# The last steps of the rotation tables move from GpSimd to VectorE, ahead of the key convolution

## What was changed

The loop of GpSimd ends after five doublings (32 columns) and no longer multiplies sinT by the sign. VectorE waits for those five and makes the last two doublings (to 64 and to 128 columns) and the sign before its key convolution. It has nine operations for a doubling where GpSimd has eleven: the product with the cosine and the sum or difference are one scalar_tensor_tensor. The signal "tables" is gone.

```diff
+        POOL_DOUBLINGS = (S // 4).bit_length() - 1
...
                 m = 1
-                while m < S:
+                while m < S // 4:
                     p.add(g.tensor_scalar(m1[:, 0:m], sinT[:, 0:m], C["sin"], None, ALU.mult))
...
                     m *= 2
-                g.tensor_scalar(sinT[:, :], sinT[:, :], C["sign"], None, ALU.mult).then_inc(s["tables"], 1)
+                assert p.n == 2 + 11 * POOL_DOUBLINGS
 
                 pool.wait_ge(K.loads, 16 * (len(K.first) - 2))
...
+                dve.wait_ge(s["loops"], 2 + 11 * POOL_DOUBLINGS)
+                for m in (S // 4, S // 2):
+                    v.add(V.tensor_scalar(m1[:, 0:m], sinT[:, 0:m], C["sin"], None, ALU.mult))
+                    v.add(V.tensor_scalar(m2[:, 0:m], cosT[:, 0:m], C["sin"], None, ALU.mult))
+                    v.add(V.tensor_tensor(out=C["sin2"], in0=C["sin"], in1=C["sin"], op=ALU.mult))
+                    v.add(V.tensor_tensor(out=C["angle_k"], in0=C["sin"], in1=C["cos"], op=ALU.mult))
+                    v.link(V.tensor_tensor(out=C["cos2"], in0=C["cos"], in1=C["cos"], op=ALU.mult))
+                    v.add(V.scalar_tensor_tensor(cosT[:, m:2 * m], cosT[:, 0:m], C["cos"], m1[:, 0:m], ALU.mult, ALU.subtract))
+                    v.link(V.scalar_tensor_tensor(sinT[:, m:2 * m], sinT[:, 0:m], C["cos"], m2[:, 0:m], ALU.mult, ALU.add))
+                    v.add(V.tensor_tensor(out=C["sin"], in0=C["angle_k"], in1=C["angle_k"], op=ALU.add))
+                    v.link(V.tensor_tensor(out=C["cos"], in0=C["cos2"], in1=C["sin2"], op=ALU.subtract))
+                v.link(V.tensor_scalar(sinT[:, :], sinT[:, :], C["sign"], None, ALU.mult))
                 conv(0)
 
-                dve.wait_ge(s["tables"], 1)
                 for c in range(NC):
```

More of the change, by code:

```diff
@@ L251, in attn0_front @@
              "rs_spread", "np_ready", "ctrl_mm", "ctrl_in", "conv", "silu_in", "p20c_mm", "qkv_ready",
-             "angle", "tables", "loops", "diag", "conv_v", "silu_v", "tail_mm", "tail_in", "gate_mm", "gate_in", "tail_sig", "gate_sig",
+             "angle", "loops", "diag", "conv_v", "silu_v", "tail_mm", "tail_in", "gate_mm", "gate_in", "tail_sig", "gate_sig",
              "gb_transposed", "gb_ready", "quarter")
```

## The program it belongs to

```python
def _causal_dwconv_silu(x, w):              # x [b, s, d], w [d, 4]
    xp = jnp.pad(x, ((0, 0), (k - 1, 0), (0, 0)))
    out = sum((xp[:, i:i + s, :] * w[:, i] for i in range(k)))
    return jax.nn.silu(out)
def _p20_scan(x, decay_log, theta):
    u = jax.lax.complex(xc[..., 0], xc[..., 1])
    a = jnp.exp(-jnp.exp(decay_log)) * jnp.exp(1j * theta)
    def step(carry, u_t):
        st = carry * a + u_t
        return (st, st)
...
p20_read = _p20_scan(hidden, p20_decay_log, p20_theta)
normed_p20 = _rmsnorm(p20_read, vnorm_scale)
p20_q, p20_k, p20_v = jnp.split(normed_p20 @ p20c_W, 3, axis=-1)
ctrl = hidden @ ctrl_W + ctrl_b
q_in = _causal_dwconv_silu(q_in, qconv_w)   # k_in and v_in alike
queries = (q_in + ramp * p20_q).reshape(b, s, H, HD)   # keys and values alike
```

## Baseline

| what | us |
|---|---|
| median of 3 runs | 851.97 (850.76 to 853.56) |
| profiled execution, time and span | 852.36, 850.6 |
| VectorE, key convolution (L473, L475) | 24.67 to 33.13 |
| VectorE, first rotation and scan of four chunks (L485 to L489) | 37.73 to 50.69 |
| VectorE, second rotation, first chunk starts (L494) | 50.72 |
| second chunk starts | 52.78 |
| VectorE, second rotation, last chunk (L494 to L496) | 60.20 to 62.34 |
| VectorE, query convolution starts (L473) | 62.26 |
| store of the keys issued (L292) | 84.96 |

### Profiler output for the unedited kernel

The page is one execution under the profiler, slowest core; times in us unless marked ns, Lnnn a source line. Parts: engine busy times, 40 slices in busy tenths (PEclk is TensorE's granted clock), DMA queues, the critical chain, the costliest instruction groups (busy, mean ns, idle before and its releaser), DMA issues. The chain is left out here.

```text
span 850.6 us, 14410 instructions
## 1 busy us (share of the span) xinstructions
PE 586.7 (69%) x4953; PEld 315.9 (37%) x4978; DVE 620.1 (73%) x2057; ACT 407.3 (48%) x855; POOL 187.0 (22%) x235
## 2 busy tenths in 40 slices
PE   2798311227767767779724679998899995899363
PEld 1345211113434434445521336666433331455211
DVE  6688599889789889765377646775568885554787
ACT  3524234334434434422326356665578884477253
POOL 6800000220220220220000020001069993103000
PEclk9999855557678677769855777999789997899756
DMA  2000950000000000000010000000000000000001
GB/s 74 0 1 0 301 133 17 13 0 14 13 0 14 13 1 13 14 7 7 1 50 0 1 2 3 4 5 2 0 1 1 1 1 0 1 2 2 1 0 50
DMA packets 36684, 16.21 MB, mean 19 GB/s; under 512 B 21571, under 2 KB 34435, under 8 KB 36227
## 3 DMA queue, kind: packets, MB, share of 16 engines
q1 hardware_dynamic: 36610, 15.29, 7.1%
HBM read 10.05 MB, written 5.24 MB: 18 GB/s over the span
## 5 line engine op out<-in xcount | busy, mean ns | idle before, releaser
L540 PE MATMUL ps<-bandmask,identb 128*128 128x512 bf16 x377 | 130.4, 444 | 12.9 <-DVE r_minus_A L1013 9.5
L834 ACT ACTIVATE r_decayed<-r_hist,gb 128x64 f32<-128x64 f32 x256 | 75.0, 340 | 114.4 <-DVE r_hist L998 113.5
L738 PE MATMUL ps<-ctrl_W,WT 128*128 128x16 f32 x254 | 56.8, 301 | 39.5 <-DVE ctrl_W L1007 38.8
L738 PEld LDWEIGHTS ps<-ctrl_W,WT 128*128 128x128 f32 x254 | 49.2, 236 | 89.8 <-DVE ctrl_W L1007 87.2
L540 PEld LDWEIGHTS ps<-bandmask,identb 128*128 128x128 bf16 x400 | 43.8, 138 | 48.4 <-issue 39.7
L1997 DVE TENSOR_REDUCE tops<-ps 128x8 f32<-128x1024 f32 x32 | 39.2, 1224 | 18.2 <-PE ps L1883 18.2
L868 ACT ACTIVATE ctrl_W<-ps 128x16 f32<-128x16 f32 x128 | 23.3, 182 | 54.2 <-PE ps L738 51.1
L1976 POOL TENSOR_TENSOR t_halves<-t_e 128x512 f32<-128x512 f32 x32 | 40.7, 1272 | 30.5 <-ACT t_e L1947 29.9
L984 DVE TENSOR_TENSOR r_prod<-r_hist,r_kbt 128x72 f32<-128x72 f32 x256 | 47.1, 224 | 0.1
L698 POOL TENSOR_SCALAR r_ms<-r_ms 128x32 f32<-128x32 f32 x8 | 2.1, 258 | 201.4 <-DVE r_ms L1033 201.4
L998 DVE TENSOR_TENSOR r_hist<-r_decayed,r_outer 128x64 f32<-128x64 f32 x256 | 45.3, 216 | 0.4 <-DVE r_hist L998 0.4
(11 more groups left out here) (413 smaller groups left out, 1380.4 us busy)
## 6 DMA issues: line engine op xcount, KB each, us to landing
qkv_dram<-f_qkv SPq DMA_DIRECT2D x3, 1024.0 KB, 6.4
heads_k<-qkv_dram SPq DMA_DIRECT2D x1, 1024.0 KB, 8.9
heads_v<-qkv_dram SPq DMA_DIRECT2D x1, 1024.0 KB, 9.4
heads_q<-qkv_dram SPq DMA_DIRECT2D x1, 1024.0 KB, 5.2
o_dram<-heads_q SPq DMA_DIRECT2D x8, 128.0 KB, 1.7
r_oT<-o_dram SPq DMA_DIRECT2D x8, 128.0 KB, 2.9
out_dram<-x_res SPq DMA_DIRECT2D x4, 256.0 KB, 2.6
xnT<-in_L_ffn_w_dram SPq DMA_DIRECT2D x2, 256.0 KB, 3.6
```

Of the source, the lines that this page charges most:

```text
L540: nc.tensor.matmul(out, K.identb[:, :], K.bandmask[:, :, :].rearrange("p a k -> p (a k)"), start=True, stop=True, skip_group_check=True)
L738: nc.tensor.matmul(step_cols(n), K.wt["L0_xattn_A"], gs[:, n % 2, :], start=False, stop=True, skip_group_check=True).then_inc(s["fed"], 1)
L834: nc.scalar.activation(decayed[:, h, :, :], hist[:, t, h, :, 0:HD], ACT.Copy, scale=gam[:, h, t:t + 1]).then_inc(s["decayed"], 1)
```

## Expected

VectorE was taken to set the end where the change acts, without rest except two gaps. Minus 4.6, minus 3.1, plus 1.6 made the query convolution 6.1 us earlier, all reaching the end: 846.0 us, range 843.4 to 849.5.

## On the chip

Change in run time: -0.58%.

The changed kernel takes 848.0 us (median of 6 runs, 845.25 to 849.3); the kernel before, timed beside it, 852.76 us (850.76 to 854.45). The ratio is 0.9942, with a 95% interval of 0.9921 to 0.9963: 0.58% faster, 4.9 us of 852, between 3.2 and 6.7. The profiled execution took 847.44 us, its span is 845.7 us (850.6 before).

What follows compares the result with a forecast made beforehand.

Steps and rivals of the forecast that it cites:

- Where GpSimd lost its time: GpSimd's table building: fifth doubling ends at 23.7 us; only the sixth, beside VectorE's key convolution, was slow.
- The price of the tables on VectorE: Ahead of VectorE's key convolution: 19 small operations with seven waits take 2.6 us, starting it 1.6 us later (26.3).
- The two gaps: VectorE's waits for GpSimd's tables (4.6 us) and, in the second rotation, for TensorE's swaps (3.1 us): both go.
- The sum of the prediction: At VectorE's query convolution: minus 4.6, minus 3.1, plus 1.6, so 6.1 us earlier.
- TensorE's chain: Value convolution from 34.1 us, first swap near 38.2, last swap at 52.6; VectorE comes for it at 53.9.
- the strongest way to the other side: TensorE at half clock for three chunks: last swap near 66 us, kernel about 857 us; slower was given 0.04.
- All of it reaches the end: Behind the query convolution VectorE, stores and loads form a chain, so all 6.1 us should reach the kernel's end.

## Afterwards

### Why the prediction was right in direction, with a gain about a microsecond too high

**The main cause.** In the kernel before, GpSimd makes the rotation tables and behind them the diagonals of the value convolution, and its sixth of seven doublings runs beside VectorE's key convolution and is held up by it: 10.0 us against 2.6 us with VectorE silent, measured in a kernel that only moved VectorE's wait for the tables ahead of the convolution. That made two engines late: VectorE waited 4.6 us for the tables, and TensorE, free at 34.1 us, could start its value convolution only at 40.4, so that VectorE waited another 3.1 us for its last swaps. The change has the diagonals done at 26.15 us and the tables at 27.2 us, ahead of the convolution, and the query convolution of VectorE starts at 56.76 us instead of 62.26, 5.5 us earlier. Both had to become early. With the diagonals held back behind the key convolution and everything else as changed, the kernel took 852.93 us, the time of before (ratio 1.0004), with VectorE waiting 4.9 us for swaps; with only the diagonals moved forward and the tables left to GpSimd it took 850.57 us (ratio 0.998, not told apart from 1). That last kernel had its tables 1.5 us later than before, so it shows what the diagonals are worth together with that price and not alone.

The Trainium skill, "SBUF — State Buffer", section "Who interferes with whom", says that a VectorE instruction with two SBUF inputs contends with a GpSimd instruction that reads SBUF, that their shared port pair is an exclusive lock, and that the order of issue decides who blocks. The trace agrees: GpSimd's operations on one column took 0.19 us with VectorE silent and 2.25 us beside a convolution step of 2.4 us.

**Where GpSimd lost its time.** The prediction said the sixth doubling was slow because it ran beside the convolution. That was right, as the 2.6 us above show.

**The price of the tables on VectorE.** The prediction estimated 2.6 us for 18 small operations and the sign, and a key convolution 1.6 us later (26.3). This is the step that missed: they took 3.45 us (23.75 to 27.20), and the convolution started 2.53 us later. The estimate counted too little for operations that don't depend on each other: two follow at 0.07 us when they have one column, but at 0.15 to 0.2 us with 32 or 64. And it left out that GpSimd builds its diagonals at the same time: with GpSimd made to wait, the same operations took 3.10 us (23.78 to 26.88). So 0.5 us were too low an estimate and 0.35, by one profile of each kernel, contention, now in the other direction. That the delay of the key convolution is paid nearly in full was measured by leaving the two doublings out: the key convolution started 2.96 us earlier, the query convolution 2.92 us, and the kernel took 844.55 us.

**The two gaps.** The prediction took VectorE's waits for the tables and for TensorE's swaps as gone, 4.6 and 3.1 us. Both went. From the two traces: the key convolution starts 2.53 us later, the first rotation 2.04 us earlier, the first rotation with its scans is 0.17 us shorter (12.99 to 12.82), and the second 3.29 us (11.54 to 8.25): 2.04 + 0.17 + 3.29 = 5.50. The sum of the prediction was 6.1, and what lacks is the price of the tables (2.53 - 1.6 = 0.9) less 0.3 gained beside the gaps. Adding the gaps was right for the whole change only: with the diagonals held back, the first gap was closed as here, and the query convolution started only 0.5 us earlier than before.

**TensorE's chain.** The prediction had its last swap at 52.6 us, 1.3 us ahead of VectorE. It came at 54.66, 0.04 us ahead. The prediction had the full clock throughout; but TensorE waited 2.82 us for the first scan, and its next ten matmuls took 2.07 + 4.34 = 6.4 us instead of 1.02 + 3.60 = 4.6. That is a small piece of what the prediction named as the strongest way to the other side (the half clock between chunks): it cost 1.8 us on TensorE and, by those 0.04 us, nothing on VectorE. So the second gap closed with nearly nothing to spare, where 1.3 us of reserve had been worked out; that no more was lost here was partly luck.

**All of it reaches the end.** The prediction expected the whole gain of the query convolution at the end. Of its 5.5 us, 5.44 were there at the first step of the recurrences. When VectorE ended its last work on n_hq it was 6.04; where the 0.6 us between come from isn't shown. In the last 7 us of the profiled execution 1.1 us went again, leaving 4.9. There TensorE's clock rose late. Windows from the end of that last work on n_hq to the end of the span, before and then after; the columns are the window, its length, busy us of TensorE's matmuls, its weight loads, VectorE, ScalarE and GpSimd, the granted clock, DMA share and GB/s:

```profile
844.55:850.60 6.05, 2.06 (x13) 1.14 (x11) 2.58 (x5) 1.23 (x2) 0.00 (x0) 1.00 0.62 173
```

```profile
838.51:845.70 7.19, 3.53 (x16) 2.25 (x14) 2.65 (x4) 1.37 (x2) 0.00 (x0) 0.74 0.50 146
```

This stretch took 6.05 us before and 7.19 after. In the changed kernel without its last two doublings it took 6.15 us at a clock of 0.98, and in the other three kernels, two of which have the tables made by GpSimd as before, 6.94 to 7.26 us at 0.74 or 0.75. So this piece goes with the moment at which the clock rises, in kernels with the same instructions there; that the change moves that moment isn't shown by one profile each. The time predicted was 846.0, measured 848.0, within the range of 843.4 to 849.5; the gain by the ratio, 4.9 us (3.2 to 6.7), agrees with the 5.5 us of the front, and can't tell 5.5 from 4.9.

### What to carry to other kernels

When two waits of one engine go back to the same slow helper, ask for each by which chain it comes and what happens if only one is cured: here either half alone was worth about 1 us or less at the query convolution and both 5.5 us. Before work is taken away from GpSimd, look whether it is slow or held up: the same one-column operation at 0.19 and 2.25 us says held up, and then the order of the two engines' work is the lever, as well as the engine. A chain of small operations ahead of everything is paid nearly in full from the moment at which the next step has its inputs (3.45 us of them delayed the key convolution by 2.53), so price it from rows of the same shape, and count what runs beside it.

### What the runs showed of the hardware

TensorE's clock falls after an idle time has begun, but not at a fixed point of it. In the changed kernel TensorE had nothing to do from 36.2 to 39.0 us at a granted clock of 0.99, and ran the ten matmuls behind it at a mean of 0.72. Windows of the changed kernel, columns as above:

```profile
36.20:39.00 2.80, 0.00 (x0) 0.00 (x0) 2.73 (x5) 0.70 (x2) 0.00 (x0) 0.99 0.00 0
39.00:45.10 6.10, 6.08 (x11) 2.68 (x12) 5.96 (x8) 0.00 (x0) 0.00 (x0) 0.72 0.00 0
```

```profile
38.00:39.00 1.00, 0.00 (x0) 0.00 (x0) 1.00 (x2) 0.00 (x0) 0.00 (x0) 0.97 0.00 0
39.00:40.00 1.00, 0.98 (x1) 0.50 (x2) 1.00 (x2) 0.00 (x0) 0.00 (x0) 0.50 0.00 0
```

There the fall to the half clock came just as TensorE started again. In the kernel before, idle from 34.1 to 40.4 us, it came within the idle time:

```profile
37.00:38.00 1.00, 0.00 (x0) 0.00 (x0) 0.28 (x1) 0.68 (x1) 0.97 (x2) 1.00 0.00 0
38.00:39.00 1.00, 0.00 (x0) 0.00 (x0) 1.00 (x2) 0.00 (x0) 1.00 (x3) 0.64 0.00 0
39.00:40.00 1.00, 0.00 (x0) 0.00 (x0) 0.93 (x3) 0.00 (x0) 1.00 (x2) 0.50 0.00 0
```

With only the diagonals moved forward, where the idle time was 5.34 us, it fell within it too, and the ten matmuls behind it ran at a mean of 0.62:

```profile
37.20:42.50 5.30, 0.01 (x1) 0.00 (x0) 3.21 (x5) 0.71 (x2) 1.76 (x7) 0.86 0.00 0
42.50:49.50 7.00, 6.95 (x10) 2.94 (x11) 6.86 (x10) 0.00 (x0) 0.00 (x0) 0.62 0.00 0
```

So an idle time is paid behind it, but not in proportion to its length: 1.8 us for 2.82, 3.2 for 4.90 (the diagonals held back, eight matmuls in 6.77 us against 3.60), 2.75 for 5.34 (2.08 + 5.29 against 4.62), and 2.4 for 6.26 (the kernel before, 6.03 against 3.60). The Trainium skill, "TensorE: Matmul & The Clock Gate", section "What's actually happening", names two levels, 1.2 and 2.4 GHz. The trace agrees, with swaps of two matmuls at 2.07 us and at 1.02.

GpSimd's four diagonals had several prices for the same work: 2.41 us beside VectorE's small operations, 2.73 (the kernel before) and 3.60 beside its first rotation, and 7.00, 7.08 and 9.07 beside its key convolution, by how much of it they met. VectorE was slowed far less, by one profile of each kernel: the first rotation with its scans took 0.17 us longer with the diagonals beside it, the table operations 0.35.
